# A table more picked by matmul in the last group, and a rearranged loading phase and group 0

## The chip, the cores and the metric

The kernel runs on one core of one Trainium2 chip. The metric is the device time of one execution in microseconds. The core's engines work side by side and meet at semaphores: PE (TensorE) multiplies matrices, DVE (VectorE) and ACT (ScalarE) work elementwise, POOL (GpSimd) here only issues gathers, SP (SyncE) only issues transfers; SP, ACT and POOL each issue transfers from their instruction stream in order.

## The reference

A recommendation tower over 2048 samples, all in float32. Each sample has a dense vector of 128 values and 26 identifiers, one for each of 26 tables with rows of 128 values. Thirteen tables have 1000 rows, the others 1250, 12500 or 125000.

```
e  = stack([tbl_f[ids[:, f]] for f in range(26)], axis=1)        # 2048 x 26 x 128
sd = einsum('bfd,bd->bf', e, dense);  ss = einsum('bfd,bgd->bfg', e, e)
z  = concat([dense, sd, ss[:, upper triangle]], axis=1)          # 128 + 26 + 325
h  = concat([z, dense], axis=1)                                  # 607
h  = max(h @ W_top1 + b_top1, 0); h = max(h @ W_top2 + b_top2, 0)   # 512, 256
y  = h @ W_top3                                                  # 2048 x 1
```

## The kernel before, in words

The batch is cut into 8 groups (g) of 256 samples, each of 2 tiles of 128. A sample has 27 vectors ("slots"): the dense one and 26 table rows. ET holds those of a group, transposed, features on the partitions.

**Two ways to a table row.** Sixteen tables are gathered: for each tile and table POOL issues one indirect transfer (L448) into E, a ring of three tiles, and PE transposes the rows through a bank (L487, `transpose_rows`), in five runs of a tile: slots 0-3, 4-7, 8-11, 12-15 and 16 alone. ACT copies most runs from the bank to ET, DVE copies runs 1 and 3 of a group's second tile (L787). Ten tables of 1000 rows are picked instead: they stay on chip, split into a high part (`table_hi`, made by ACT at L745) and the rest (`table_lo`, made by DVE at L889). For a pick (`pick`, L468) DVE makes a one-hot matrix (eight instructions, `onehot`, L780) from the identifiers that SP loads as `rows`, and PE does 16 matmuls, 8 chunks by the two parts. The one-hots have a ring of three.

**The rest of a group.** PE forms all products of slots by small matmuls, eight units of 16 (`gram`, L505); ACT copies them out (L668); they are written to HBM as `squares` by SP and ACT (L318) and read back as the rows of zT (L332), whose high and low parts feed layer 1 (L537, L543); the dense part of layer 1 (L519), layer 2 (L559, L567) and layer 3 (L579) follow. Each weight is used in a high and a low part too.

**Order.** Nothing is scheduled at run time: each engine runs a list written by hand. On PE a group g is: transposes of the second tile's runs 0 and 1, layer 3 of g-1, gram 0 and 1, run 2, gram 2 and 3, runs 3 and 4, pick 0 of g+1, gram 4 to 7, pick 1, dense part of layer 1, picks 2 to 5, the five runs of the first tile of g+1, picks 6 and 7, layer 1, pick 8, layer 2, pick 9. So every pick for g+1 lies in group g, between its chain of dependent steps. In the last group there is no next group, and PE waits for the way through HBM with filler matmuls.

**The loading phase.** Ahead of group 0 SP loads the ten raw tables through a ring of three slots, each when DVE has made the low part of the table three before it (L382). ACT makes each high part, and also copies picked banks and transposed runs in between. ACT asks for W_top1 (`w1p` and `w1a`, L747, L748) after table 4; both land in E's third tile, so that POOL's gathers for the first tile of group 1 wait for the pieces of `w1p_lo` and for `w1d_lo`. W_top2 and the tail of W_top1 (`w1b`) land in ring slots that are free again. PE's pick k of group 0 waits for `table_lo` k. DVE makes the low parts of all weights before group 0 begins, and the one-hots 0 and 1 of group 1 before it copies the transposed runs.

The other names: `wait_copied` waits until a bank was copied out, `onehot_used` counts finished picks, `w1_done` the pieces of `w1p_lo`, `w1_ready` says that `w1d_lo` is there. `shared` holds the raw ring before group 0 and the gram copies afterwards.

Of the kernel before, what the change touches and what calls it, by code (L numbers as in the profile page):

```python
# [55 lines left out]
VC = 8  # L56
VP = P
PICKED = [f for f in range(NF) if VOCAB[f] == SMALL][:NX]
GATHERED = [f for f in range(NF) if f not in PICKED]
# [31 lines left out]
WEIGHTS_AFTER = 4  # L91
# [9 lines left out]
NPU = len(PICK_UNITS)  # L101

DVE_RUNS = (1, 3)

# [20 lines left out]

def group_uses(g):
    def uses(kind, units, group=g):
        return [(kind, group, u) for u in units]

    more = g + 1 < NGROUP  # L130
    out = uses("T", [NT, NT + 1])
    out += uses("L3", [0], g - 1) if g else []
    out += uses("G", [0, 1]) + uses("T", [NT + 2]) + uses("G", [2, 3])
    out += uses("T", [NT + 3, NT + 4])
    out += uses("PICK", [0], g + 1) if more else []
    out += uses("G", range(4, GUNITS)) + uses("L1", [0, 1])
    if more:
        out += uses("PICK", [1, 2], g + 1) + uses("T", range(NT), g + 1) + uses("PICK", [3], g + 1)
    out += uses("L2", [0, 1])
    out += uses("PICK", [4], g + 1) if more else []  # L140
    return out if more else out + uses("L3", [0])
# [10 lines left out]
def build(nc, dense, idx, rows, gathered_tables, picked_tables, w1p, w1a, w1b, b1, w2, b2, w3,  # L152
          ident_in, vid_in, squares, last_squares, y):
    with ExitStack() as ctx:
# [30 lines left out]
        ones = sb("ones", [P, 1])  # L185
        ident = sb("ident", [P, P])
# [6 lines left out]
        w1_raw = E[:, ETILES - 1, :, :].rearrange("p a b -> p (a b)")  # L193
        w1p_raw = w1_raw[:, 0:len(CHUNK) * H1].rearrange("p (c m) -> p c m", c=len(CHUNK))
        w1a_raw = w1_raw[:, len(CHUNK) * H1:(len(CHUNK) + 1) * H1]
# [22 lines left out]

        hi_ready = sem("hi_ready")
# [101 lines left out]
        def read_pairs(eng, g, reads):  # L321

            eng.wait_ge(squares_written, 16 * WRITES * (g + 1))
            if g:

                eng.wait_ge(z_hi_ready, g)
                eng.wait_ge(z_lo_ready, g)
            else:
                eng.wait_ge(z_cleared, 1)
            cells = squares[g % 2, :, :, :, :].rearrange("j s f p -> (s f) j p")  # L330
# [22 lines left out]
        def _(sync):  # L353
# [51 lines left out]
            def load_next_rows(ns):  # L405
                for n in ns:
                    if n < NX * NGROUP:
                        load_rows(*divmod(n, NX))


            load_next_rows(range(NX, 2 * NX - 1))
            for g in range(NGROUP):
                if g + 2 < NGROUP:
                    load_idx(g + 2)
                    load_dense(g + 2)
                if g < LAST:
                    write_squares(sync, g, (0, 1))
                    read_pairs(sync, g, sync_reads(g))
                load_next_rows(range(NX * (g + 2) - 1, NX * (g + 3) - 1))
# [10 lines left out]
        @block.gpsimd  # L430
        def _(pool):
            for g in range(NGROUP):
                h = g % 2
                pool.wait_ge(idx_loaded[h], g // 2 * 16 + 16)
                for t in range(TILES):
                    tile = TILES * g + t
                    for run, (s, n) in enumerate(TRUNS):
# [15 lines left out]
            for t in range(TILES):  # L453
                read_last_pairs(pool, t, READS[:POOL_READS[t]], half_loaded_pool)
# [3 lines left out]
        def _(pe):  # L458
            def pick(g, k):

                n = NX * g + k
                unit, half = divmod(k, 2)
                pe.wait_ge(onehot_ready, n + 1)
                if half == 0:
                    wait_empty(pe, "PICK", g, unit)
                for c in range(VC):
                    for part in (table_hi, table_lo):
                        last = nc.tensor.matmul(  # L468
                            bank[bank_of(("PICK", g, unit))][:, half * GROUP:(half + 1) * GROUP],
                            part[:, k, c * D:(c + 1) * D], onehot[:, n % RING, c, :],  # L470
                            start=(c == 0 and part is table_hi), stop=(c == VC - 1 and part is table_lo))
                last.then_inc(onehot_used, 1)
# [17 lines left out]
            def gram(g, units):  # L490

                for u in units:
                    t, first = divmod(u, GUNITS // TILES)
                    if first == 0:
                        wait_copied(pe, "T", g, range(NT * t, NT * (t + 1)))
                    if u == 0:
                        wait_copied(pe, "PICK", g, range(NPU))
# [94 lines left out]
            for k in range(NX):  # L592
                pe.wait_ge(lo_ready, k + 1)
                pick(0, k)
                if k == 0:
                    pe.wait_ge(consts_loaded, 16 * 2)
                transpose_rows(0, PROLOGUE_T[k])
            for g in range(NGROUP):
# [14 lines left out]
                if more:  # L613
                    for k in (2, 3, 4, 5):
                        pick(g + 1, k)
                    transpose_rows(g + 1, range(NT))
# [11 lines left out]
                if more:  # L628
                    pick(g + 1, 9)
                else:  # L630
# [4 lines left out]
        def _(act):  # L635
# [9 lines left out]
            def copy_picked(g, unit):  # L645
# [4 lines left out]
                s, n = NG + 1 + ks[0], len(ks)  # L650
# [20 lines left out]
            def group(g, more):  # L671
                copy_rows(g, [NT])
                if g:
                    store_y(g - 1)
                copy_gram(g, [0, 1])
                copy_rows(g, [NT + 2])
                copy_gram(g, [2, 3])
                copy_rows(g, [NT + 4])
# [3 lines left out]
                                     ET[:, :, :, 0].rearrange("d p j -> d j p"), ACT.Copy).then_inc(x_hi_ready, 1)  # L682
                copy_gram(g, range(4, GUNITS))
                if more:
# [5 lines left out]
                    copy_rows(g + 1, range(NT))  # L690
# [9 lines left out]
                if more:  # L700
                    copy_picked(g + 1, 3)

# [14 lines left out]
                if more:  # L717
                    copy_picked(g + 1, 4)
                else:
# [23 lines left out]
            for n in range(NX):  # L743
# [5 lines left out]
                if n == NX - 2:  # L749
# [13 lines left out]
            act.wait_ge(w1d_sum, 1)  # L763
            nc.scalar.activation(w1d_hi[:, :], w1a_raw, ACT.Copy).then_inc(w1_hi_ready, 1)
            act.wait_ge(w2_ready, 1)
            act.wait_ge(lo_ready, NX)
# [5 lines left out]
        def _(dve):  # L772
# [16 lines left out]
            def group(g, more):  # L789
# [18 lines left out]
                last.then_inc(x_lo_ready, 1)  # L808
                onehots([3, 4, 5, 6, 7, 8, 9])
# [43 lines left out]
                if ahead:  # L853
                    make_onehot(g + 2, 0)

# [25 lines left out]
            def low_w1(c):  # L881

                nc.vector.tensor_tensor(w1p_lo[:, c, :], w1p_raw[:, c, :], w1p_hi[:, c, :].bitcast(F32),
                                        op=ALU.subtract).then_inc(w1_done, 1)

# [6 lines left out]

            for n in range(RING):
                make_onehot(0, n)
            low_table(0)
            low_table(1)
            make_onehot(0, RING)
            for n in range(2, RING + 1):
                low_table(n)
            for n in range(RING + 1, NX):  # L900
                if n == NX - 1:

                    dve.wait_ge(w1_hi_ready, 1)
                    low_w1(0)
                make_onehot(0, n)
                low_table(n)

# [6 lines left out]
            low_w1(1)  # L914
            low_w1(2)
            dve.wait_ge(w1d_sum, 1)
            dve.wait_ge(w1_hi_ready, 2)
            nc.vector.tensor_tensor(w1d_lo[:, :], w1a_raw, w1d_hi[:, :].bitcast(F32),
                                    op=ALU.subtract).then_inc(w1_ready, 1)
# [58 lines left out]
```

## Time and profile before

| | us |
|---|---|
| median of 3 runs (lowest, highest) | 359.36 (358.54, 359.36) |
| the profiled execution's own time | 359.72 |
| its span in the trace | 357.9 |
| busy in it: PE, DVE, POOL, ACT | 327.8, 270.5, 251.9, 140.4 |

The span runs from the first to the last recorded instruction; 1.8 us of the execution's own time lie outside it. An engine's busy time leaves out waiting and the issuing of transfers. POOL's busy time is rough: its gathers start every 1.25 us, with 0.94 us counted as busy in each.

### The profile page before, as it was taken

The page shows a single profiled execution, that of the slowest core. Times are in us where ns is not written, and L with a number is a line of the kernel's source. Part 1 is how long each engine was busy: PE and PEld are TensorE (multiplying, and loading weights), DVE is VectorE, ACT ScalarE, POOL GpSimd, SP SyncE. Part 2 cuts the span into 40 slices and gives each one's busy share as a digit, 9 for nine tenths or more (in the row PEclk, how much of TensorE's full clock was granted, in tenths as well). Part 3 has the DMA queues.
Part 4 walks back from the last instruction along what each step waited for, and adds up shares of the span by engine and source line. Part 5 has one row for each costly group of instructions (what it writes and reads, how often), then busy time and mean ns, then how long its engine had stood idle before and what let it go on. Part 6 is the DMA issues. An engine that isn't in the chain of part 4 may idle for free.

```text
span 357.9 us, 10525 instructions
## 1 busy us (share of the span) xinstructions
PE 327.8 (92%) x4256; PEld 316.0 (88%) x4256; DVE 270.5 (76%) x785; ACT 140.4 (39%) x238; POOL 251.9 (70%) x267
## 2 busy tenths in 40 slices
PE   0386678999999999999999999999999999999996
PEld 0385668999899999999999999999999989999895
DVE  4789999797679786988679768879679767973113
ACT  1345644152534244153525263243525253434402
POOL 5777777777777777777777777777777777775210
PEclk9999999999999999999999999999999999999999
DMA  5989666665364554587266735486367735421320
GB/s 125 275 254 314 222 103 140 177 120 117 84 165 120 93 122 104 162 99 126 76 176 125 122 87 136 126 98 127 79 177 111 126 85 146 113 60 46 92 41 0
DMA packets 42722, 45.38 MB, mean 127 GB/s; under 512 B 22623, under 2 KB 35650, under 8 KB 42674
## 3 DMA queue, kind: packets, MB, share of 16 engines
q1 hardware_dynamic: 28548, 23.05, 32.7%
q0 software_dynamic: 8416, 16.89, 18.4%
q10 hardware_dynamic: 5710, 4.76, 4.5%
q8 instruction: 34, 0.56, 0.7%
q14 instruction: 14, 0.11, 0.1%
HBM read 38.47 MB, written 6.20 MB: 125 GB/s over the span
## 4 chain that ended last, share of the span: by engine, by line
PE 78%; DVE 11%; DMA 6%; issue 2%; ACT 2%; SPq 1%; ACTq 0%; DVEq 0%
PE bank_E L468 37%; PE bank_G L505 15%; DVE onehot L780 8%; PE bank_H L537 6%; PE bank_T L487 4%; PE bank_G L559 4%; PE bank_H L543 3%; PE bank_H L519 3%; DMA shared<-in_tbl 2%; PE bank_G L567 2%; PE bank_H L487 2%; PE bank_G L487 1%; DVE table_lo L889 1%; DMA ident<-in_ident 1%; PE bank_T L579 1%
## 5 line engine op out<-in xcount | busy, mean ns | idle before, releaser
L448 POOL DMA_INDIRECT E<-in_tbl,idx x256 | 247.5, 967 | 80.2 <-issue 77.5
L780 DVE TENSOR_SCALAR onehot<-rows,vid 128x256 fp32r<-128x256 int32 x640 | 200.0, 386 | 24.4 <-PE bank_E L468 19.8
L468 PE MATMUL bank_E<-onehot,table_hi 128*128 128x256 f32 x640 | 160.2, 289 | 24.3 <-DVE table_lo L889 24.0
L468 PE MATMUL bank_E<-onehot,table_lo 128*128 128x256 f32 x640 | 157.4, 285 | 0.0
L468 PEld LDWEIGHTS bank_E<-onehot,table_hi 128*128 128x128 f32 x640 | 124.1, 194 | 26.1 <-DVE table_lo L889 25.5
L468 PEld LDWEIGHTS bank_E<-onehot,table_lo 128*128 128x128 f32 x640 | 124.2, 194 | 0.2 <-issue 0.2
L651 ACT ACTIVATE ET<-bank_E 128x512 f32<-128x512 f32 x40 | 32.9, 822 | 98.6 <-PE bank_E L468 95.6
L505 PEld LDWEIGHTS bank_G<-ET 128*54 128x54 f32 x2048 | 53.9, 130 | 8.3 <-issue 6.3
L505 PE MATMUL bank_G<-ET 128*54 128x54 f32 x2048 | 57.0, 214 | 2.4 <-DVE ET L787 1.9
L668 ACT ACTIVATE shared<-bank_G 119x432 f32<-119x432 f32 x64 | 34.0, 532 | 34.5 <-PE bank_G L505 27.7
L840 DVE TENSOR_SCALAR bank_H<-bank_H,b_sb 128x256 f32<-128x256 f32 x32 | 13.3, 486 | 19.0 <-PE bank_H L543 19.0
L537 PE MATMUL bank_H<-zT_hi,w1p_hi 128*128 128x256 f32 (+1 forms) x96 | 23.0, 281 | 0.4 <-ACT zT_hi L698 0.4
L537 PE MATMUL bank_H<-zT_hi,w1p_lo 128*128 128x256 f32 (+1 forms) x96 | 22.9, 280 | 0.0
L787 DVE COPY ET<-bank_T 128x512 f32<-128x512 f32 x8 | 5.5, 692 | 22.3 <-PE bank_T L487 22.3
L487 PE MATMUL bank_T<-ident,E 128*128 128x128 f32 x128 | 20.1, 280 | 0.0
L642 ACT ACTIVATE ET<-bank_T 128x512 f32<-128x512 f32 (+1 forms) x32 | 19.1, 632 | 2.4 <-PE bank_T L487 2.1
L537 PEld LDWEIGHTS bank_H<-zT_hi,w1p_hi 128*128 128x128 f32 (+1 forms) x96 | 18.1, 188 | 0.6 <-issue 0.6
L537 PEld LDWEIGHTS bank_H<-zT_hi,w1p_lo 128*128 128x128 f32 (+1 forms) x96 | 18.2, 189 | 0.0
L559 PE MATMUL bank_G<-h1T_hi,w_hi 128*128 128x256 f32 x64 | 15.6, 283 | 0.4 <-issue 0.3
L706 ACT ACTIVATE h1T_hi<-bank_H,b_sb 128x256 fp32r<-128x256 f32 x16 | 6.7, 471 | 23.3 <-PE bank_H L543 23.3
L559 PE MATMUL bank_G<-h1T_hi,w_lo 128*128 128x256 f32 x64 | 15.4, 281 | 0.0
L487 PEld LDWEIGHTS bank_T<-ident,E 128*128 128x128 f32 x128 | 14.2, 140 | 0.9
(62 smaller groups left out, 291.4 us busy)
## 6 DMA issues: line engine op xcount, KB each, us to landing
rows<-in_rows SPq DMA_DIRECT2D x80, 128.0 KB
shared<-in_tbl SPq DMA_DIRECT2D x10, 512.0 KB, 6.8
E<-in_tbl,idx POOLq DMA_INDIRECT x256
squares<-shared ACTq DMA_DIRECT2D x14, 189.0 KB
squares<-shared SPq DMA_DIRECT2D x14, 189.0 KB
zT<-squares SPq DMA_DIRECT2D x56, 26.0 KB
dense<-in_dense SPq DMA_DIRECT2D x8, 128.0 KB
E<-in_w1p ACTq DMA_DIRECT2D x1, 768.0 KB, 7.6
```

The costliest lines, as they stand in the source:

```text
L448: pool.indirect_dma_start(out=E[:, tile % ETILES, table, :], out_offset=None, in_=gathered_tables[table], in_offset=bass.IndirectOffsetOnA ...
L468: last = nc.tensor.matmul(bank[bank_of(("PICK", g, unit))][:, half * GROUP:(half + 1) * GROUP], part[:, k, c * D:(c + 1) * D], onehot[:, n ...
L487: last = nc.tensor.transpose(bank[b][:, k * P:(k + 1) * P], src, ident[:, :])
L505: last = nc.tensor.matmul(bank[b][r0:r0 + PROWS, k * PROWS:(k + 1) * PROWS], pair, pair, start=True, stop=True, tile_position=(0, r0))
L519: nc.tensor.matmul(l1_out(m), w[:, m * P:(m + 1) * P], x[:, :], start=(m % 2 == 0 and n == 0), stop=False)
L537: nc.tensor.matmul(l1_out(m), w[0:n, c, m * P:(m + 1) * P], zT_hi[0:n, c, :], start=False, stop=False)
L559: nc.tensor.matmul(bank[bank_of(("L2", g, u))][:, 0:GROUP], w[:, c, u * P:(u + 1) * P], h1T_hi[:, c, :], start=(c == 0 and w is w2_hi), st ...
L642: nc.scalar.activation(et_slots(u), t_rows(g, u), ACT.Copy).then_inc(bank_empty[bank_of(("T", g, u))], 1)
L651: nc.scalar.activation(ET[:, :, :, s:s + n], bank[b][:, 0:n * GROUP].rearrange("d (f j p) -> d p j f", f=n, j=NJ), ACT.Copy).then_inc(bank ...
L668: nc.scalar.activation(out, bank[b][0:ROWS, 0:UNIT_P * PROWS].rearrange("m (k c) -> m c k", k=UNIT_P), ACT.Copy).then_inc(bank_empty[b], 1)
L780: last = nc.vector.tensor_scalar(onehot[:, n % RING, c, :], rows_sb[n % ROWRING][:, :], vid[:, c:c + 1], None, op0=ALU.is_equal)
L840: last = nc.vector.tensor_scalar(l1_out(m), l1_out(m), b1_sb[:, m:m + 1], 0.0, op0=ALU.add, op1=ALU.max)
```

## The change

Three things are changed together.

1. **Loading phase.** SP asks for raw table 0 ahead of the identifiers of pick 1. DVE alternates one-hot and low part, one one-hot ahead, instead of three one-hots first. A pick does its 8 high matmuls, then its 8 low ones (in all groups), and in group 0 waits for each part by itself. W_top1 is asked for after table 7, not 4; its high part is made after table 9, not between 8's and 9's; `w1p` moves to tables 4 to 15 of E's third tile and `w1a` to zT, so the first three gathers of that tile wait for nothing and the later ones for pieces of `w1p_lo`. All of `w1p_lo` comes after `w2_lo` and the sum w1a + w1b.
2. **Group 0.** `w1d_hi` and `w1d_lo` are made inside group 0, after x_hi and x_lo. DVE makes one-hot 1 of group 1 after its two copies, not before, and one-hot 2 after `w1d_lo`. PE does pick 0 of group 1 between runs 3 and 4 of the second tile.
3. **Last group.** An eleventh table of 1000 rows (23) is gathered in groups 0 to 6 and picked in the last one. SP loads it in group 6, behind the identifiers of the tenth, into E's second tile; ACT and DVE split it over `table_hi` 0 and `table_lo` 0; DVE makes one more one-hot, PE does 16 more matmuls after pick 9, ACT one more copy. Two gathers, two transposes and two 128x128 copies of the last group go.

```diff
+GATHERED = [f for f in range(NF) if f not in PICKED and f != EXTRA] + [EXTRA]
-WEIGHTS_AFTER = 4
+WEIGHTS_AFTER = 7
+W1_TABLE = 4
+AHEAD_FROM = 2
+PICK_UNITS.append([NX])
+def turned(g, t):
+    return range(NT * t, NT * (t + 1) - (g == LAST))
...
             load_rows(0, 0)
+            load_raw(0)
             load_rows(0, 1)
-            load_raw(0)
+            load_raw(1)
             load_rows(0, 2)
-            load_raw(1)
...
+                    if g + 1 == LAST:
+                        load_next_rows([NX * NGROUP - 1])
+                        wait_full(sync, "T", g, 2 * NT - 1)
+                        sync.dma_start(extra_raw, gathered_extra.rearrange("(p c) d -> p (c d)", c=VC)
+                                       ).then_inc(extra_loaded, 16)
...
-                        if tile == ETILES - 1:
-                            pool.wait_ge(w1_done, min((s + n - 2) // (H1 // D) + 1, len(CHUNK)))
-                            if (s + n - 2) // (H1 // D) == len(CHUNK):
-                                pool.wait_ge(w1_ready, 1)
+                        pieces = min(len(CHUNK), (s + n - 2 - W1_TABLE) // (H1 // D) + 1)
+                        if tile == ETILES - 1 and pieces:
+                            pool.wait_ge(w1_done, pieces)
...
+                if k == NX:
+                    pe.wait_ge(extra_lo_ready, 1)
-                for c in range(VC):
-                    for part in (table_hi, table_lo):
+                for part, ready in ((table_hi, hi_ready), (table_lo, lo_ready)):
+                    if g == 0:
+                        pe.wait_ge(ready, k + 1)
+                    for c in range(VC):
...
-                transpose_rows(g, (NT + 3, NT + 4))
+                units = turned(g, 1)[3:]
+                transpose_rows(g, units if g else units[:1])
                 if more:
                     pick(g + 1, 0)
+                if g == 0:
+                    transpose_rows(g, units[1:])
...
                     pick(g + 1, 9)
+                    if g + 1 == LAST:
+                        pick(LAST, NX)
...
+                if g == 0:
+                    nc.scalar.activation(w1d_hi[:, :], w1a_raw, ACT.Copy).then_inc(w1_hi_ready, 1)
...
+                    if g + 1 == LAST:
+                        act.wait_ge(extra_loaded, 16)
+                        act.wait_ge(onehot_used, picked(LAST, 0))
+                        nc.scalar.activation(table_hi[:, 0, :], extra_raw, ACT.Copy).then_inc(extra_hi_ready, 1)
...
-                if n == NX - 2:
+                if n == NX - 1:
                     act.wait_ge(w1a_loaded, 16 * 2)
                     nc.scalar.activation(w1p_hi[:, :, :], w1p_raw[:, :, :], ACT.Copy).then_inc(w1_hi_ready, 1)
...
-                onehots([1])
+                if g:
+                    onehots([1])
                 for run in DVE_RUNS:
                     copy_rows(g, run)
-                onehots([2])
+                onehots([2] if g else [1])
...
+                if g == 0:
+                    dve.wait_ge(w1d_sum, 1)
+                    dve.wait_ge(w1_hi_ready, 2)
+                    nc.vector.tensor_tensor(w1d_lo[:, :], w1a_raw, w1d_hi[:, :].bitcast(F32),
+                                            op=ALU.subtract).then_inc(w1_ready, 1)
+                    onehots([2])
...
+                elif more:
+                    dve.wait_ge(extra_hi_ready, 1)
+                    nc.vector.tensor_tensor(table_lo[:, 0, :], extra_raw, table_hi[:, 0, :].bitcast(F32),
+                                            op=ALU.subtract).then_inc(extra_lo_ready, 1)
+                    make_onehot(LAST, NX)
...
+            for n in range(AHEAD_FROM):
                 make_onehot(0, n)
                 low_table(n)
+            make_onehot(0, AHEAD_FROM)
+            for n in range(AHEAD_FROM, NX):
+                if n + 1 < NX:
+                    make_onehot(0, n + 1)
+                low_table(n)
```

## Rows read from the trace of the kernel before

**Rows 1.** The chain of waits, in order of time: start us, us, what.
```profile
28.02 8.85 DMA shared<-in_tbl
...
45.82 1.28 DVE table_lo L889
...
56.18 1.21 DVE ET L787 x2
57.39 0.97 issue
58.36 3.44 PE bank_G L505 x127
...
62.09 2.07 PE bank_E L468 x16
...
81.78 1.43 PE bank_H L543 x12
...
324.85 1.92 PE bank_E L468 x16
```

**Rows 2.** A group's stretch: length, busy time of each engine, clock, DMA share, GB/s.
```profile
249.26:288.53 39.27, 39.27 (x526) 38.19 (x528) 31.82 (x97) 15.84 (x28) 29.72 (x32) 1.00 0.62 121
```

**Rows 3.** The timeline of DVE: start us, us, instruction.
```profile
5.78 7.44 DVE L780 TENSOR_SCALAR onehot<-rows,vid 128x256 fp32r<-128x256 int32 x24 [3.94 <-DMA ident<-in_ident]
...
30.35 1.27 DVE L889 TENSOR_TENSOR table_lo<-shared,table_hi 128x1024 fp32r<-128x1024 f32 x1
...
47.01 1.22 DVE L909 TENSOR_TENSOR w_lo<-shared,w_hi 128x1024 fp32r<-128x1024 f32 x1
...
48.75 1.32 DVE L883 TENSOR_TENSOR w1p_lo<-E,w1p_hi 128x512 fp32r<-128x512 f32 x2
...
51.32 4.86 DVE L780 TENSOR_SCALAR onehot<-rows,vid 128x256 fp32r<-128x256 int32 x16
...
79.83 1.08 DVE L815 TENSOR_TENSOR zT_lo<-zT,zT_hi 128x256 fp32r<-128x256 f32 x3
...
321.85 1.29 DVE L833 TENSOR_TENSOR h1T_lo<-bank_H,h1T_hi 128x512 fp32r<-128x512 f32 x2
```

**Rows 4.** The timeline of ACT.
```profile
9.40 1.06 ACT L745 ACTIVATE table_hi<-shared 128x1024 fp32r<-128x1024 f32 x1 [3.30 <-DMA shared<-in_tbl]
...
40.25 1.47 ACT L752 ACTIVATE w1p_hi<-E 128x1536 fp32r<-128x1536 f32 x1
...
55.42 0.45 ACT L642 ACTIVATE ET<-bank_H 128x128 f32<-128x128 f32 x1 [0.15 <-PE bank_H L487]
```

**Rows 5.** Transfers by line: size, median us from issue to landing.
```profile
shared<-in_tbl SPq DMA_DIRECT2D x10, 512.0 KB, 6.8
...
E<-in_w1p ACTq DMA_DIRECT2D x1, 768.0 KB, 7.6
...
E<-in_w1a ACTq DMA_DIRECT2D x1, 256.0 KB, 9.8
```

**Rows 6.** The timeline of the issuing queues of ACT and SP.
```profile
25.02 0.39 ACTq L747 DMA_DIRECT2D E<-in_w1p  x1
...
62.47 0.79 SPq L318 DMA_DIRECT2D squares<-shared  x2
...
73.57 25.70 SPq L375 DMA_DIRECT2D rows<-in_rows  x10
```

**Rows 7.** The timeline of POOL, late in group 6; the second is its last gather.
```profile
305.97 0.94 POOL L448 DMA_INDIRECT E<-in_tbl,idx  x1 [0.30 <-issue]
...
327.21 0.94 POOL L448 DMA_INDIRECT E<-in_tbl,idx  x1 [0.30 <-issue]
```

**Rows 8.** The timeline of PE: runs 2 and 3 of the last group's first tile.
```profile
310.86 1.04 PE L487 MATMUL bank_G<-ident,E 128*128 128x128 f32 x8
```

**Rows 9.** Stretches behind POOL's last gather, with the columns of rows 2.
```profile
329.00:329.25 0.25, 0.25 (x19) 0.25 (x16) 0.00 (x0) 0.10 (x1) 0.00 (x0) 1.00 0.39 98
329.25:329.50 0.25, 0.25 (x19) 0.25 (x16) 0.00 (x0) 0.25 (x1) 0.00 (x0) 1.00 0.03 4
```

More of the change, by code:

```diff
@@ L58 @@
 PICKED = [f for f in range(NF) if VOCAB[f] == SMALL][:NX]
-GATHERED = [f for f in range(NF) if f not in PICKED]
+EXTRA = [f for f in range(NF) if VOCAB[f] == SMALL][NX]
+GATHERED = [f for f in range(NF) if f not in PICKED and f != EXTRA] + [EXTRA]
 NG = len(GATHERED)
@@ L130, in group_uses @@
     more = g + 1 < NGROUP
+    full = NT if more else NT - 1
     out = uses("T", [NT, NT + 1])
@@ L133, in group_uses @@
     out += uses("G", [0, 1]) + uses("T", [NT + 2]) + uses("G", [2, 3])
-    out += uses("T", [NT + 3, NT + 4])
+    out += uses("T", range(NT + 3, NT + full))
     out += uses("PICK", [0], g + 1) if more else []
@@ L137, in group_uses @@
     if more:
-        out += uses("PICK", [1, 2], g + 1) + uses("T", range(NT), g + 1) + uses("PICK", [3], g + 1)
+        out += uses("PICK", [1, 2], g + 1) + uses("T", turned(g + 1, 0), g + 1) + uses("PICK", [3], g + 1)
     out += uses("L2", [0, 1])
-    out += uses("PICK", [4], g + 1) if more else []
+    out += uses("PICK", [4] if g + 1 < LAST else [4, NPU], g + 1) if more else []
     return out if more else out + uses("L3", [0])
@@ L149, with build @@
                for n, use in enumerate(USES)}
-def build(nc, dense, idx, rows, gathered_tables, picked_tables, w1p, w1a, w1b, b1, w2, b2, w3,
+def build(nc, dense, idx, rows, gathered_tables, picked_tables, gathered_extra, w1p, w1a, w1b, b1, w2, b2, w3,
           ident_in, vid_in, squares, last_squares, y):
@@ L418, in _ @@
                     read_pairs(sync, g, sync_reads(g))
-                load_next_rows(range(NX * (g + 2) - 1, NX * (g + 3) - 1))
+                    if g + 1 == LAST:
[3 more added lines that the diff above has]
+                                       ).then_inc(extra_loaded, 16)
+                load_next_rows(n for n in range(NX * (g + 2) - 1, NX * (g + 3) - 1) if n != NX * NGROUP - 1)
             write_last_squares(sync, 0, range(NJ))
@@ L436, in _ @@
                     tile = TILES * g + t
-                    for run, (s, n) in enumerate(TRUNS):
-                        if tile == ETILES - 1:
-                            pool.wait_ge(w1_done, min((s + n - 2) // (H1 // D) + 1, len(CHUNK)))
-                            if (s + n - 2) // (H1 // D) == len(CHUNK):
-                                pool.wait_ge(w1_ready, 1)
+                    for run, (s, n) in enumerate(TRUNS[:len(turned(g, t))]):
+                        pieces = min(len(CHUNK), (s + n - 2 - W1_TABLE) // (H1 // D) + 1)
+                        if tile == ETILES - 1 and pieces:
+                            pool.wait_ge(w1_done, pieces)
                         if tile >= ETILES:
@@ L494, in gram @@
                     if first == 0:
-                        wait_copied(pe, "T", g, range(NT * t, NT * (t + 1)))
+                        wait_copied(pe, "T", g, turned(g, t))
                     if u == 0:
-                        wait_copied(pe, "PICK", g, range(NPU))
+                        wait_copied(pe, "PICK", g, range(NPU + (g == LAST)))
                     wait_empty(pe, "G", g, u)
@@ L592, in _ @@
             for k in range(NX):
-                pe.wait_ge(lo_ready, k + 1)
                 pick(0, k)
@@ L615, in _ @@
                         pick(g + 1, k)
-                    transpose_rows(g + 1, range(NT))
+                    transpose_rows(g + 1, turned(g + 1, 0))
                     for k in (6, 7):
@@ L674, in group @@
                     store_y(g - 1)
+                else:
+                    act.wait_ge(w2_ready, 1)
+                    act.wait_ge(w1d_sum, 1)
+                    act.wait_ge(lo_ready, NX)
                 copy_gram(g, [0, 1])
@@ L689, in group @@
                     copy_picked(g + 1, 2)
-                    copy_rows(g + 1, range(NT))
+                    copy_rows(g + 1, turned(g + 1, 0))
                     act.wait_ge(z_loaded, 16 * len(READS) * (g + 1))
@@ L762, in _ @@
             copy_rows(0, PROLOGUE_T[NX - 1])
[L763 to L766, printed above, removed]
             for g in range(NGROUP):
@@ L913, in _ @@
             nc.vector.tensor_tensor(w1a_raw, w1a_raw, w1b_raw, op=ALU.add).then_inc(w1d_sum, 1)
[L914 to L919, printed above, removed]
+            dve.wait_ge(w1_hi_ready, 1)
+            for c in range(len(CHUNK)):
+                nc.vector.tensor_tensor(w1p_lo[:, c, :], w1p_raw[:, c, :], w1p_hi[:, c, :].bitcast(F32),
+                                        op=ALU.subtract).then_inc(w1_done, 1)
             make_onehot(1, 0)
@@ L946 @@
         "idx": np.ascontiguousarray(ids[:, GATHERED]).reshape(BATCH // P, P, NG),
-        "rows": np.ascontiguousarray(ids[:, PICKED].T.reshape(NX, NGROUP, TILES, NJ, NQ).transpose(0, 1, 3, 2, 4)
-                                     ).reshape(1, NX, BATCH),
+        "rows": np.ascontiguousarray(ids[:, PICKED + [EXTRA]].T.reshape(NX + 1, NGROUP, TILES, NJ, NQ)
+                                     .transpose(0, 1, 3, 2, 4)).reshape(1, NX + 1, BATCH),
         "w1p": w1p,
@@ L961 @@
         host[f"tbl_{f}"] = np.ascontiguousarray(inputs[f"tbl_{f}"])
-    for f in PICKED:
+    for f in PICKED + [EXTRA]:
         padded = np.zeros((VP * VC, D), np.float32)
```

36 lines of the change are left out of this document (17 added, 19 removed).

## Prediction

> **What bounds the kernel now.** I read the busy shares first, then a group's stretch, then the chain, then each engine's timeline up to group 0. From group 1 on the kernel is PE: in the stretch of one group PE is busy 39.27 of 39.27 us, DVE 31.82 [rows 2]. The chain gives the same picture: from 62.09 nearly everything in it is PE [rows 1]. So a saving counts only if it lets PE begin pick 1 of group 1 (62.09) earlier and nothing takes it back, and any matmul added to a group costs its full time. Ahead of 62.09 the chain runs through DVE's low parts and one-hots, ACT, and raw tables that land late (8.85 us for one) [rows 1]. The last link is DVE: two copies end at 57.39, and gram 4 starts at 58.36 [rows 1].
>
> POOL is nearly a second bound. A gather starts every 1.25 us; 32 make 40 us, more than PE's 39.3, and the last of all starts at 327.21 [rows 2, 7]. PE cannot be much earlier than the gathers.
>
> All times below are in the profiled execution: 359.72 us, of which 357.9 is span; it lies 0.36 above the median of 359.36. I work out a difference and put it on the median.
>
> **The loading phase.** I follow DVE. One-hots of eight instructions cost 2.45 (7.44 for 24, 4.86 for 16), a low part 1.2 to 1.27 [rows 3]. After the change table 0's high part, which waited for its raw table until 9.40 [rows 4], comes perhaps 0.5 earlier, since one transfer of identifiers less goes ahead: 8.9 + 1.06 + 1.2 gives low part 0 at 11.2. Then 3.7 a table: low part 4 at about 28.3, 6 at 35.7, 8 at 43. PE's picks fit in between even at the rate of the first ones.
>
> Raw table 7 is asked for when low part 4 is done, 28.3, and takes 6.8 (the median) [rows 5], so ACT asks for W_top1 near 35, where before it did at 25.02 [rows 6]. W_top1's second transfer then took 9.8 [rows 5] beside raw tables; now raw 8, raw 9 and W_top2 are beside it, as many bytes. It lands near 45, with bounds from 42 (the first one's 7.6 less what a thinner stream saves) to 47.5. Raw 9, asked for at 35.7, takes between 6.8 and 8.85 [rows 1, 5]: it lands at 42.5 to 44.5, its high part is there by 43.6 to 45.6. Call X the later of the two; I take 45.0, between them.
>
> What follows X is a fixed string. ACT: `w1p_hi` 1.47 [rows 4], `w2_hi` as long as a table's high part, 1.06: X + 2.6. DVE waits there: `w2_lo` 1.15, the sum 0.6, three pieces of `w1p_lo` 1.9 (1.32 for two), one-hot 0 of group 1 2.45 [rows 3]: X + 8.7. PE does pick 0 (1.92 [rows 1]), then the transpose of slot 16, and ACT's copy of it, 0.45 [rows 4], with 0.4 of handing over: gram 4 starts at X + 11.6. DVE's two copies (1.2 [rows 1]) end before that, under the pick. Before, it was 58.36 [rows 1]. **Gain G = 46.8 - X, 1.8 us at X = 45.0.** Group 0's own grams 0 to 3 need the copy of picks 8 and 9, which stands behind `w2_hi` on ACT: X + 3.4, ahead of what they are needed for. The 0.97 between DVE's copies and gram 4 [rows 1] no row explains; I count it as gone; if it returns, G loses up to 0.7.
>
> `w1d_hi` and `w1d_lo` (0.6 each) and one-hots 1 and 2 now come under gram 4 to 7 and pick 1, some 5.4 us of PE [rows 1]; one-hot 2 ends at X + 16, PE wants it at X + 17: hidden. But it is nearer the edge than before.
>
> **What is late next.** *Gathers.* The last group's first tile needs, for run 3, the gather that starts at 305.97 and is done at 306.91 [rows 7]. How long till it lands: POOL's last gather ends at 328.15, and traffic has ceased by 329.25 to 329.50 [rows 7, 9], so 1.3 us. PE transposes run 3 in the second half of the stretch from 310.86, at 311.3 [rows 8]. Slack 3.1 us: G above that is lost. POOL itself does not move: the first gather that waits for `w1p_lo` finds it at X + 5, as early as it comes to it. The Trainium skill ("DMA: Bandwidth & Descriptors", section "Anatomy of one DMA") gives a transfer issued by GpSimd a fixed cost of about 2.0 us; With it the slack would be 2.4: the sum stays, since G is 1.8, and only the best case shrinks by 0.7. The row decides for 1.3 as far as traffic goes; when the semaphore fires no row shows.
>
> *The way through HBM in group 0.* SP puts its half of the squares out only after the identifiers that wait for one-hot 2 of group 1, and two more transfers: X + 17.9, so 62.9 against 62.47 [rows 6], while PE is 1.8 earlier. Before, the reads were out at 73.57, and from there to the end of zT's low part (79.83 + 1.08) it took 7.3 us, through the tenth identifiers' landing and their one-hot [rows 3, 6]. PE wants it at 81.78 [rows 1], so the slack was 0.9; now 0.9 - 1.8 - 0.4 = -1.3. Against it, ACT's half now leaves some 2 us ahead of SP's, and SP's shares the queues with less. The cost is between 0 and 1.3; I take 0.3, nearer none, since half the bytes are then already there.
>
> *High matmuls ahead of low ones.* Same count, same operands. In group 0, the last pick ends 1 us after its low part instead of 2.2 (45.82 + 1.28 to 49.35 was before [rows 1] with a copy's wait); that is under ACT's string above. In later groups nothing: between -0.1 and 0.1 a group.
>
> **The last group.** The added pick is 16 matmuls, 1.92 us [rows 1], in a stretch in which PE has no gap [rows 2]: on the path in full. Its operands: DVE is free at 323.1 [rows 3], then 1.2 + 2.45 gives 326.8, and PE comes to it at 324.85 + 1.92 = 326.77 [rows 1, 3]: a stall of 0.1, up to 0.5. The raw table, asked for near 311, lands at 318 by the 6.8 of the crowded loading phase [rows 5]; ACT's high part, 1.06, is done at 319, ahead of its next work. Price 0, up to 1.5 if it lands at 321. One transpose of slot 16 in the first tile goes (-0.1), the second tile's was under DVE's copy (0); two gathers go, on POOL's side, which only removes the one gather that would have been even tighter than run 3's.
>
> **The sum.** -1.8 + 0.3 + 1.92 + 0.1 - 0.1 = +0.4 us. Two changes that cancel. With the chance that X is a little earlier than taken I state 359.6, which is 359.36 + 0.2 (own range 358.4 to 360.4).
>
> **Rivals.** *1, late weights (slower).* W_top1 is asked for 10 us later and ACT does its high part ahead of everything that group 0 needs. If it lands after 46, X + 11.6 is past 57.6, G is under 0.8 and the sum above +1.2; at 47.5 G is -0.7 and the time 359.36 + 0.7 + 0.3 + 1.9 = 362.3; in the middle 361.0. For: its 9.8 us, and a loading phase in which tables were 8.85 under way. Against: the traffic that made them late was W_top1's own. Chance 0.23.
>
> *2, the loading phase gives all it can (faster).* Raw 9 and W_top1 land by 43: G = 3.8, cut to 3.1 by the gathers. Sum -3.1 + 1.9 = -1.2: 358.2. For: the raw ring has slack when W_top1 is out of its way, and 7.6 from 35 is 42.6. Against: both must be early, and zT's way must not bind. POOL could also run earlier than in this trace. Chance 0.22.
>
> *3, zT's way binds in full.* PE stalls 1.3 ahead of layer 1's low part in group 0: sum +1.4, 360.8. Speaking for it: the same string of identifiers, one-hot and low part on every group's edge. Chance 0.06.
>
> *4, the high-first order or the extra table do not do what they say*, a stall elsewhere: inside the range.
>
> **How the numbers follow.** Forecast 0.49, rivals 0.23, 0.22, 0.06. What this kernel's measurement can tell from no change is 0.3%, 1.08 us: below 358.28 faster, above 360.44 slower. Faster 0.21 (rival 2 sits at that edge, a few executions of the forecast fall under it), same 0.50, slower 0.29 (rivals 1 and 3). The range takes both: 357.8 to 361.6.
>
> **What the profile after would show.** Gram 4 of group 0 at 56.6 and pick 1 of group 1 at 60.3; DVE idle 1 to 2 us ahead of `w2_lo`, released by ACT; W_top1's second transfer near 10 us; PE's stretch of a group unchanged at 39.3; in group 6 a pick after pick 9 with a gap of 0.1 ahead; no wait of PE for E. The forecast is wrong if pick 1 of group 1 starts before 59 or after 61.3, if PE shows waits for gathers or for zT's parts, or if the last group begins other than 1.9 later in its frame.

## The result and the profile after

The changed kernel takes 360.71 us (median of 9), the kernel before 359.44 (9 runs on the same chip): ratio 1.0041, 95% interval 1.0027 to 1.0055. It is slower by 1.3 us: inside the stated range of 357.8 to 361.6, outside the 358.4 to 360.4 that the prediction gave to its forecast alone, and just beyond the 0.3% up to which "no change" was forecast as the likeliest. Both profiled executions lie near their medians, 360.68 and 359.72; the 0.96 us between them is what the rows below account for.

The chain of waits of the changed kernel, with the columns of [rows 1]:

```profile
53.12 0.43 ACT ET L682
53.55 3.72 issue
57.27 4.88 PE bank_G L540 x126
62.14 2.11 PE bank_E L503 x16
...
323.87 4.09 PE bank_E L503 x32
327.96 0.87 PE bank_H L522 x8
```

Pick 1 of group 1 starts at 62.14; before, at 62.09 [rows 1]. That is later than the 61.3 which the prediction named as a sign of being wrong. So the whole rearrangement of the loading phase and of group 0 brought nothing to PE. The step ahead of it did come early: ACT's last copy ends at 53.55, 3.8 us before the copies that released gram 4 in [rows 1]. Then come 3.72 us of "issue", time in which PE waits for nothing that the profile shows, and gram 4 to 7 take 4.88 instead of 3.44. At the other end the last two picks of group 6 take 4.09; one took 1.92 [rows 1].

PE's weight loads, from its timeline, show that no semaphore holds it:

```profile
53.59 0.12 PEld L540 LDWEIGHTS bank_G<-ET 128*54 128x54 f32 x1 [0.74 <-ACT ET L682]
57.27 4.74 PEld L540 LDWEIGHTS bank_G<-ET 128*54 128x54 f32 x127 [3.55 <-issue]
```

The first weight load of gram 4 starts 0.05 behind ACT's copy, so every wait ahead of gram 4 was over at 53.59. The second one, for which nothing more has to be waited for, starts 3.7 us later, and with it the first matmul.

Stretches of the changed kernel (columns of [rows 2]; the last three are the granted clock, the busy share of the transfer engines and the GB/s they moved):

```profile
51.00:52.00 1.00, 1.00 (x11) 1.00 (x10) 0.90 (x3) 0.05 (x1) 0.69 (x2) 1.00 0.99 66
52.00:53.00 1.00, 1.00 (x10) 0.84 (x8) 1.00 (x5) 0.00 (x0) 0.69 (x2) 1.00 1.18 88
...
58.00:59.00 1.00, 1.00 (x28) 1.00 (x26) 1.00 (x4) 0.00 (x0) 0.84 (x1) 0.50 0.63 180
```

Two things stand there. The transfer engines are fully busy and move only 66 to 88 GB/s; in the kernel before, from 31 to 36, a share of 1.03 to 1.07 went with 364 to 416 (in packets of 2.3 KB in the mean, here of 1 KB). And behind the gap the clock is 0.50, the lower of its two levels (1.2 GHz), while gram 4 to 7 run: 1.4 us more.

The queues of the changed kernel from 54 to 55 (packets, MB, share of 16 engines):

```profile
q1 hardware_dynamic: 74, 0.06, 54.9%
q0 software_dynamic: 60, 0.14, 41.4%
q8 instruction: 1, 0.02, 6.1%
```

Queue q8 carries packets of kind "instruction", 34 of 16 KB in the execution. One such block starts to arrive in the quarter of a us from 54.75 on, and PE goes on at 57.27. (All times of blocks are given so, by the start of their quarter.) In the kernel before, a block came at 55.75, and PE went on at 58.36, behind the 0.97 that [rows 1] left unexplained. The Trainium skill ("Runtime: NRT & Kernel Launch", section "Instruction fetch mechanics") says that a sequencer fetches its instructions in blocks of 16 KiB, 256 instructions, over a DMA queue of its own while it executes; the 16 KB packets agree, and PE's some 8500 matmuls and weight loads would fill 33 such blocks. It also says that this is hidden by the rate at which instructions are issued; here it is not.

The steps of the prediction that came earlier than forecast, from ACT's timeline and the transfers by line:

```profile
7.20 1.06 ACT L799 ACTIVATE table_hi<-shared 128x1024 fp32r<-128x1024 f32 x1 [2.34 <-DMA shared<-in_tbl]
...
32.11 0.39 ACTq L801 DMA_DIRECT2D E<-in_w1p  x1
...
41.25 1.47 ACT L806 ACTIVATE w1p_hi<-E 128x1536 fp32r<-128x1536 f32 x1
43.04 1.06 ACT L814 ACTIVATE w_hi<-shared 128x1024 fp32r<-128x1024 f32 x1 [0.31 <-DMA shared<-in_w]
```
```profile
shared<-in_tbl SPq DMA_DIRECT2D x10, 512.0 KB, 5.9
E<-in_w1p ACTq DMA_DIRECT2D x1, 768.0 KB, 5.6
...
zT<-in_w1a ACTq DMA_DIRECT2D x1, 256.0 KB, 6.0
```

The first high part begins at 7.20, not 9.40 [rows 4]; W_top1's second transfer took 6.0, not 9.8 [rows 5]. So `w1p_hi` begins at 41.25.

### The profile page after: what moved, and what is told of

Its sections match the earlier page's. It is cut to its first block, busy times and chain, and to the rows that moved or that the text cites. A ratio compares the mean times of both kernels' runs of the same rounds, so it can differ in the third digit from the quotient of the medians.

```text
span 358.9 us, 10561 instructions
## 1 busy us (share of the span) xinstructions
PE 331.9 (92%) x4270; PEld 320.1 (89%) x4270; DVE 274.9 (77%) x794; ACT 142.0 (40%) x238; POOL 249.6 (70%) x265
## 4 chain that ended last, share of the span: by engine, by line
PE 83%; DVE 9%; DMA 3%; issue 2%; ACT 1%; SPq 1%; ACTq 0%
PE bank_E L503 39%; PE bank_G L540 16%; PE bank_H L572 6%; DVE onehot L830 6%; PE bank_T L522 5%; PE bank_G L594 4%; PE bank_H L578 3%; PE bank_H L554 3%; DVE table_lo L946 3%; PE bank_H L522 2%; PE bank_G L602 2%; PE bank_G L522 2%; DMA shared<-in_tbl 2%; PE bank_T L614 1%; DMA last_squares<-shared 1%
## 5 line engine op out<-in xcount | busy, mean ns | idle before, releaser
L830 DVE TENSOR_SCALAR onehot<-rows,vid 128x256 fp32r<-128x256 int32 x648 | 203.1, 386 | 23.9 <-PE bank_E L503 19.0
L503 PE MATMUL bank_E<-onehot,table_hi 128*128 128x256 f32 x648 | 94.3, 289 | 11.0 <-ACT table_hi L799 11.0
L503 PE MATMUL bank_E<-onehot,table_lo 128*128 128x256 f32 x648 | 93.1, 287 | 7.5 <-DVE table_lo L946 7.5
L503 PEld LDWEIGHTS bank_E<-onehot,table_hi 128*128 128x128 f32 x648 | 84.1, 193 | 12.0 <-DVE onehot L830 8.6
L503 PEld LDWEIGHTS bank_E<-onehot,table_lo 128*128 128x128 f32 x648 | 85.0, 195 | 8.7 <-DVE table_lo L946 8.7
L691 ACT ACTIVATE ET<-bank_E 128x512 f32<-128x512 f32 (+1 forms) x41 | 33.7, 822 | 95.3 <-PE bank_E L503 95.3
L540 PEld LDWEIGHTS bank_G<-ET 128*54 128x54 f32 x2048 | 55.1, 133 | 11.4 <-issue 9.7
L540 PE MATMUL bank_G<-ET 128*54 128x54 f32 x2048 | 58.2, 217 | 5.5 <-issue 4.2
```

The source lines that it names most:

```text
L503: last = nc.tensor.matmul(bank[bank_of(("PICK", g, unit))][:, half * GROUP:(half + 1) * GROUP], part[:, k % NX, c * D:(c + 1) * D], onehot ...
L540: last = nc.tensor.matmul(bank[b][r0:r0 + PROWS, k * PROWS:(k + 1) * PROWS], pair, pair, start=True, stop=True, tile_position=(0, r0))
L691: nc.scalar.activation(ET[:, :, :, s:s + n], bank[b][:, 0:n * GROUP].rearrange("d (f j p) -> d p j f", f=n, j=NJ), ACT.Copy).then_inc(bank ...
L830: last = nc.vector.tensor_scalar(onehot[:, n % RING, c, :], rows_sb[n % ROWRING][:, :], vid[:, c:c + 1], None, op0=ALU.is_equal)
```

## Experiments

The reading to be tested: PE's gap is its instructions arriving late, behind loads of identifiers. SP has six of these out from 42.3 on (picks 0 to 5 of group 1), each 128 KB that all partitions read from one row of 1 KB in HBM. Every ratio below is to the kernel before, run beside it on the same chip; the chips differ between experiments, so ratios compare better than times.

**The eleventh pick out.** In the changed kernel:

```diff
-    return range(NT * t, NT * (t + 1) - (g == LAST))
+    return range(NT * t, NT * (t + 1))
...
-                    if g + 1 == LAST:
-                        pick(LAST, NX)
```
and likewise without its load, its two parts, its one-hot and its copy.

> The changed kernel without its third part: table 23 is gathered in all eight groups, no eleventh pick. Theory: the added pick costs its 16 matmuls, 1.9 us, and its small stall, and the loading phase brings almost nothing because PE stands idle ahead of gram 4 of group 0; then this one is 1.7 to 2.1 us faster than the changed kernel, near 358.7 (0.998 of before). Rival: the pick was needed, since the gathers of the last group bind without it; then this one is within 0.5 us of the changed kernel and PE shows a wait for E in group 6 or 7.

Measured: 358.87 us, ratio to before 0.9989 (0.9973 to 1.0005). Against the changed kernel's 1.0041 the pick costs 0.52%, 1.9 us, as expected. What is left, the two rearrangements, is worth nothing that can be told from noise: the gap is there (3.99 in the chain), a block of instructions arrives at 55.0. (The profiled execution took 360.99, 2.1 above the median; its rows serve for the gap alone.)

**Identifiers held back**, in the changed kernel, in it without the eleventh pick, and in the kernel before:

```diff
-                    sync.wait_ge(onehot_ready, n - ROWRING + 1)
+                    sync.wait_ge(onehot_ready, {12: 10, 13: 12, 14: 12, 15: 12}.get(n, n - ROWRING + 1))
```

> The changed kernel, with SP holding back the identifiers of picks 2 to 5 of group 1 (the first until one-hot 9 is made, the other three until one-hot 1 of group 1 is), so that not six loads of 128 KB stand in the queues while PE does grams 0 to 3 of group 0. Theory: PE's idle time of 3.7 us ahead of gram 4, in which it waits for nothing visible, is its instructions coming late through transfer engines that these loads keep busy; then gram 4 starts near 54, the half clock behind the gap is gone as well, pick 1 of group 1 starts near 58, and the time is 2.5 to 4 us below the changed kernel's: 357 to 358. Rival: the gap has to do with something else (a semaphore, the place in the program): then it stays at 3 to 4 us and the time at 360.7.

> Both edits of the two kernels before it: no eleventh pick, and identifiers held back. Theory: the two gains add up unless the gathers bind: 2.5 to 4 plus 1.9 below the changed kernel, of which PE's waits for the first tile's slot 16 in groups 6 and 7 take up to 1.5: 355.5 to 357. If the gathers bind as far as their slack in the trace of before says (some 2.4 us for slot 16), PE shows waits for E there and the time is 357 at the least.

> The kernel before, with the same identifiers held back and nothing else. Theory: its own unexplained 0.97 us ahead of gram 4 of group 0 is the same wait for instructions: it goes, 0.7 to 1 us, and the time is near 358.6. Rival: it stays, and the time is 359.4.

Measured: 362.28 us (1.0074, 1.0051 to 1.0098), 360.44 (1.0029, 1.0012 to 1.0046), 364.63 (1.0140, 1.0108 to 1.0173). The gap ahead of gram 4 went in all three, as the theory said, and all three times were missed, by 3.4 to 6.0 us. In the first, gram 4 starts at once:

```profile
53.44 3.45 PE L540 MATMUL bank_G<-ET 128*54 128x54 f32 x128 [0.51 <-ACT ET L682]
```

The block came at 48.5 and the clock stayed at the upper level. But the loads that were held now go out from 54 on, ahead of and beside the squares. The same kernel's chain, further on:

```profile
61.04 1.23 SPq L339
62.27 0.05 issue
62.32 8.44 DMA squares<-shared
...
73.47 0.78 ACT ET L691
74.25 0.51 ACT ET L682
74.76 0.14 issue
74.90 0.45 PE bank_T L522
```

SP's half of the squares stands behind identifiers 6 to 8, and takes 8.44 us to land. ACT waits for it before it issues its reads, and with ACT's stream its copies of the picked banks and of the transposed runs; PE waits 4.7 us for a bank. In the kernel before the held loads struck PE's next block of instructions:

```profile
PE bank_E L468 <- issue: 5.2, 1, 5.2
```

That is its list of waits from 40 to 70: 5.2 us ahead of pick 1 instead of 0.97 ahead of gram 4. The place fits the reading. In the kernels with a gap ahead of gram 4, PE stops behind the first weight load of gram 4; here it stops behind the first weight load of pick 1. Between the two places lie the 128 matmuls and 128 weight loads of gram 4 to 7, 256 instructions, one block. And the loads taken out of one stretch were paid for in another.

**Two held instead of four, and the squares ahead.**

```diff
+                    sync.wait_ge(onehot_ready, {14: 12, 15: 12}.get(n, n - ROWRING + 1))
...
-            load_next_rows(range(NX, 2 * NX - 1))
+            load_next_rows(range(NX, 16))
             for g in range(NGROUP):
+                if g == 0:
+                    write_squares(sync, g, (0, 1))
+                    load_next_rows(range(16, 2 * NX - 1))
```

> The changed kernel without the eleventh pick, with two edits on SP: the identifiers of picks 4 and 5 of group 1 are held until its one-hot 1 is made (those of picks 2 and 3 are not), and SP's half of group 0's squares goes out ahead of the identifiers of picks 6 to 8 and of the next group's identifiers and dense rows. Theory: four loads instead of six are through the queues by 49, so PE's instructions come in time and gram 4 starts near 53.5; and the squares go out at 57 to 58 instead of 61 to 64, so neither ACT's copies nor layer 1 wait. Then pick 1 of group 1 starts near 57, PE waits for the gathers of slot 16 in group 5, 6 or 7, and the time is 355.8 to 357.2. Rival: the bytes bind wherever they stand, and the gap only moves, to PE's instructions or to zT: 358.5 or more.

> The same two edits on SP in the changed kernel with its eleventh pick. Theory: the pick costs its 1.9 us less the wait for slot 16 of the last group's first tile, which it removes: 0.5 to 2 us above the kernel without it. Rival: where PE runs ahead of the gathers, the pick pays for itself: equal or below.

> The changed kernel without the eleventh pick, with only the second edit: squares of group 0 ahead of identifiers 6 to 8, nothing held back. Theory: the gap ahead of gram 4 stays at 3.5 to 4.5 us, as six loads are out again; the time is that of the kernel without the eleventh pick, 358.9, within 0.5. Rival: it was the way through HBM that set the time and not PE's gap: 357.5 or below.

Measured: without the eleventh pick 356.00 us, ratio 0.9907 (0.9890 to 0.9925); with it 356.50, 0.9923 (0.9904 to 0.9941); with the second edit only 358.91, 0.9998 (0.9977 to 1.0019). The first and the third differ in nothing but the two loads held: the block comes at 50.75 instead of 54.75, the gap ahead of gram 4 is nothing instead of 3.7 us, the time 2.9 us less. And now PE waits for gathers, once at 70 us and once in group 6. Its waits in the first of these kernels behind 66 us:

```profile
PE bank_G L535 <- DVE ET L823: 0.9, 1, 0.9
PE bank_G L517 <- DMA E<-in_tbl,idx: 0.5, 1, 0.5
PE bank_T L517 <- DMA E<-in_tbl,idx: 0.5, 1, 0.5
```

**One held**, else as before: the dose between.

> The fastest kernel so far, with only the identifiers of pick 5 of group 1 held: five loads are out instead of four. PE's block of instructions came at 50.75 behind four, at 54.75 behind six and at 48.5 behind three. Theory: it comes behind the loads, so here at 52 to 53.3; gram 4 starts at 54 to 55.7 and the time is 356 to 357.8. Rival: the last two loads together do it by some threshold: at 50.75 or at 54.75.

Measured: 356.18 us, 0.9914 (0.9893 to 0.9935). The block comes at 52.25, and PE's timeline has

```profile
54.85 4.99 PE L535 MATMUL bank_G<-ET 128*54 128x54 f32 x128 [2.10 <-issue]
```

With all kernels on one scale, read in quarters of a us:

| loads out | block starts to arrive at | PE idle by "issue" ahead of gram 4 |
|---|---|---|
| 3 | 48.5 and 49.0 | none |
| 4 | 50.75 (two kernels) | none |
| 5 | 52.25 | 2.1 |
| 6 | 54.75, 54.75 and 55.0 | 4.2, 4.2 and 4.5 |

PE's own steps up to there stand within 0.4 us of each other in all of them, so here it isn't PE's progress that sets when the block comes. Each load is worth 1.5 to 2.5 us of it. The packets' own times say more: with 3, 4 and 5 loads out, and with 6 in the kernel with squares ahead, the block begins within 0.3 us of the last packet of these loads. Where a seventh load is asked for at 50.3 (the changed kernel, and it without the pick), the block comes as early as without it. Only in the kernel before with identifiers held is SP's queue empty for longer, from 50.1 on: there the block begins at 52.2, and PE itself is over 4 us later than in the others. And wherever there is a gap, in these kernels or in the kernel before, PE goes on 2.3 to 2.7 us after the block begins to arrive. (The idle time counts 0.5 us of waiting for ACT's copy with it.)

**More loads of the kind.** The kernel before, with two and a half more behind those of pick 2.

> The kernel before, with two and a half loads more of the same kind (128 KB, one row of identifiers to all partitions) put behind those of pick 2 of group 1; nobody uses what they bring. Theory: PE's instructions stand behind them, so the gap of 0.97 ahead of gram 4 of group 0 grows to 3 to 5 us with a stretch of half clock behind it, and the time to 362 to 365. Rival: the gap in the changed kernel was due to the place of pick 0 or of the last transpose, not to traffic: here the gap stays near 1 and the time within 1 us of 359.4.

Measured: 358.87 us, 0.9998 (0.9982 to 1.0015): the theory missed, and the rival's numbers came. (Its reason, the place of pick 0 or of the transpose, is ruled out elsewhere: holding two loads, or copying what they read, closes the gap and leaves PE's list as it is.) The block comes at 55.75, as before, and

```profile
58.71 3.44 PE L511 MATMUL bank_G<-ET 128*54 128x54 f32 x128 [0.16 <-issue]
```

the gap is smaller, since PE got there later (`w1d_hi` was late in this execution, and the clock low from 48 to 52). The added loads read rows of group 0 and land in zT, and they cost next to nothing. From 48 to 52 SP's queue carried, in the kernel before and below it in this one (packets, MB, share):

```profile
q1 hardware_dynamic: 315, 0.29, 62.9%
q1 hardware_dynamic: 685, 0.61, 65.3%
```

So it is not how many loads or bytes wait that counts. It may be from where they read: all packets of a load read one kilobyte, and the rows in question lie 8 KB apart. (That each load reads one kilobyte can't be all of it, since the added ones do so too.) The place was put to the test by itself:

**Sixteen copies of the identifiers** in HBM, each eight partitions reading a copy of their own (16 sets of 8, not eighths, as the expectation has it); the order of all instructions as in the changed kernel without the eleventh pick.

```diff
-                               rows[:, k, g * GROUP:(g + 1) * GROUP].to_broadcast([P, GROUP])
+                               rows[:, k:k + 1, g * GROUP:(g + 1) * GROUP].to_broadcast([16, P // 16, GROUP])
```

> The changed kernel without the eleventh pick, and with the identifiers held in HBM 16 times over, so that each eighth of the partitions reads a copy of its own instead of all 128 reading one row; the order of everything is unchanged. Theory: six loads of identifiers take 10 us (43 to 53) because all their packets read the same kilobyte, and PE's block of instructions comes behind them; with copies they are through in 3 to 4 us, the block comes before 51, gram 4 starts near 53.6, and the time is 356 to 357.2. Rival: bytes or packets count and not where they are read: the block comes at 54.8, the gap stays at 3.7 and the time at 358.9.

Measured: 355.71 us, 0.9910 (0.9885 to 0.9936), 0.3 below the expected range. Six loads are out and nothing is held, and yet the block comes at 48.75 and gram 4 starts at 53.95 with no "issue" ahead. The six loads are through in 6.5 us, not in the 3 to 4 expected; with one copy and squares ahead they take 12.4. The stretches of the kernel with one copy, and below them of the one with sixteen:

```profile
46.00:49.00 3.00, 2.70 (x82) 2.50 (x84) 3.00 (x8) 1.77 (x4) 2.09 (x4) 1.00 0.70 90
49.00:52.00 3.00, 3.00 (x72) 2.94 (x69) 2.78 (x8) 1.48 (x3) 2.39 (x3) 1.00 0.77 70
```
```profile
46.00:49.00 3.00, 2.67 (x80) 2.43 (x81) 3.00 (x7) 1.78 (x5) 2.38 (x2) 1.00 0.67 186
49.00:52.00 3.00, 2.95 (x73) 2.65 (x68) 3.00 (x10) 1.55 (x3) 2.14 (x3) 1.00 0.17 48
```

The same busy share moves twice the bytes, and by 49 SP's queue is empty, where with one copy the transfer engines are at 0.77 and 70 GB/s from 49 to 52. So it was the loads, and where they read, not their size. A load that is alone (the last two of the execution) also gains: its 128 packets take 0.7 to 1.0 us with sixteen copies, 1.6 to 1.9 with one. What the runs do not separate is the kilobyte that the packets of one load share and the neighbourhood that the rows of several loads share; copies change both, and the added loads of the run before speak against the first alone.

**Copies with the other two edits, without and with the eleventh pick.**

> The same copies with the two edits on SP of the fastest kernel so far (identifiers 4 and 5 held, squares ahead). Theory: the gap is gone in both, and behind it the gathers bind, so copies add little: 355.3 to 356.2, with PE's wait for the gathers of groups 5 to 7 at 1 us or more. Rival: the copies speed up zT's way in every group: below 355.3.

> The kernel before this one with the eleventh pick. Theory: PE is held by the gathers, so that the pick's 1.9 us are partly paid by one gather less: within 0.8 us above the one without. Rival: with PE held by 2 us or more the pick pays in full: below the one without it by 0.3 or more.

Measured: 354.95 us, 0.9895 (0.9863 to 0.9926), and 356.35, 0.9934 (0.9909 to 0.9959). Both expectations were missed: the first time lies 0.35 below its range, where the rival (a faster way for zT in every group) had put it, though by its ratio it is no different from the copies alone; the second lies 1.4 above the first, not within 0.8. PE waits 1.0 us for the gathers in the first, 1.1 in the second. The first is the fastest kernel of this study by its median, but its interval overlaps those of the copies alone and of the split loads alone. By the ratios the eleventh pick costs 0.6 us with split loads and 1.4 with copies as well, against 1.9 where no gather binds, but in both pairs the intervals of the two ratios overlap. That the gather which the pick removes pays for part of it is therefore not shown; with the pick PE still waits for one in group 5, 1.3 and 1.1 us. In no pair is the kernel with the pick the faster one.

## Why the prediction was right in the time and wrong in its way

It said 359.6 and "two changes that cancel". Measured is 360.71. That this lies inside the range is in part luck: the first of the two changes is itself made of two large parts that I did not see, a loading phase 3.7 us quicker than taken and a gap that took all of it back. They cancel by chance, and only the width given to the rivals takes in the result.

- **X, the time at which table 9's high part and W_top1 are there.** Taken as 45.0, it is 41.3. This term was mis-sized by 3.7 us: I took W_top1's 9.8 us and a raw table's 6.8 us over from the crowded phase before; they took 6.0 and 5.9, and the request went out at 32.1 instead of 35. My sentence that as many bytes were beside it did not hold: three raw tables were under way beside W_top1 in the kernel before, two here. That this is why both were quicker was not tested.
- **The fixed string, X + 11.6.** 52.9 by the sum; PE was released at 53.59. Right within 0.7. Without the gap G would have been 58.36 - 53.59 = 4.8.
- **The 0.97 of issue.** "No row explains; I count it as gone; if it returns, G loses up to 0.7." This is the step that failed. It was the tail of a wait that gets longer the earlier PE comes: the block of instructions came at 55.75 before and at 54.75 after the change. The gap took 3.7 and the lower clock behind it 1.4; 0.3 of "issue" ahead of pick 1 went away; G was 4.8 - 3.7 - 1.4 + 0.3, by the rows -0.05 instead of 1.8.
- **zT's way**: 0.3 taken, nothing found: PE shows no wait there. At G = 0 it was not put to the test; the kernels with identifiers held showed that this way does bind when SP's half goes out late.
- **Gathers**: no wait in the changed kernel. The slack of 3.1 held two errors that work against each other. The landing was taken as 1.3 us after POOL is done with a gather, and the kernels in which PE waits for one show when it lands. In the kernel with sixteen copies (chain, then POOL's last gather):

```profile
304.25 3.04 DMA E<-in_tbl,idx
...
324.23 0.94 POOL L471 DMA_INDIRECT E<-in_tbl,idx  x1 [0.30 <-issue]
```

  3.04 less POOL's 0.94 is 2.1; in the four others it is 1.6 to 2.4. The fixed cost of about 2.0 us that the Trainium skill gives ("DMA: Bandwidth & Descriptors", section "Anatomy of one DMA"), and that the prediction set against the 1.3, is the nearer one. And "POOL itself does not move" failed: its last gather starts at 324.23 here and at 327.21 in [rows 7]. So PE, 5.6 us earlier than before at slot 16 of the last group's first tile, waited only 1.0.
- **The eleventh pick**: 1.92 + 0.1 on the path. Two picks took 4.09, so 2.17, and by the ratios 1.9. DVE's timeline shows where the stall comes from, as worked out:

```profile
322.07 1.21 DVE L914 TENSOR_TENSOR table_lo<-E,table_hi 128x1024 fp32r<-128x1024 f32 x1
323.21 2.52 DVE L830 TENSOR_SCALAR onehot<-rows,vid 128x256 fp32r<-128x256 int32 x8
```

The one-hot is ready at 325.7, and PE's weight loads show 0.2 of waiting for it. The answer to DVE's 321.85 in [rows 3] stands 1 us earlier here for another reason: groups 1 to 6 took 1.03 us less in this execution. In the kernel before, PE waited 0.2 for zT's low part in one of these groups and 0.3 by "issue"; what took the rest is not found, and two single executions can differ by as much. The two profiles then differ by 0.05 - 1.03 + 2.17 - 0.23 (the last group) = 0.96.

Of the rivals, the first gave the right sign by the wrong mechanism (W_top1 was early, not late), and the second was right that the loading phase had much to give. None named the supply of instructions.

**What stays open**: why the block of instructions waits for these loads, in the queue's order or in memory, and what in their sources makes them slow; the trace does not show which engine carries which packet. That the packets of q8 are PE's instructions is inferred from their kind, size and number, from PE going on 2.3 to 2.7 us after one, and from the 256 instructions between the two places where it stopped. And the kernel before was not run with sixteen copies, so how much of the 1% is the rearrangement's and how much the copies' is not known; the gap that copies could take from it is 0.97.

## What to carry to other kernels

An unexplained "issue" gap in a chain is not noise to be counted as gone: look at what the queues carry at that moment, instructions among it, before the engine is made to arrive earlier. The loads that here fanned one small row out to all partitions were slow and held back PE's instructions; try spreading their source or their times, and keep them away from stretches in which PE runs through many small instructions. And of two parts of a change, measure each alone: here one cost 1.9 us, and the other was worth nothing until the loads behind it were spread or held, and some 3 us together with that.

## What the runs showed of the hardware

- PE can stand idle for want of instructions, as far as these traces tell: 1.6 to 5.2 us in five of the kernels. In the changed kernel the transfer engines were 0.89 to 1.18 busy from 51 to 57. The small matmuls run through 128 instructions in 1.74 us (64 matmuls and 64 weight loads).
- The loads of identifiers, whose packets all read one kilobyte of HBM, ran at 62 to 92 packets a us on SP's queue (49 to 53 in the changed kernel), at a busy share of up to 1.18; read from 16 copies, twice the bytes went through at the same share. Three added loads of the same shape from other rows passed beside them at little cost.
- Behind the gap the granted clock was 0.52, 0.50, 0.50 and 0.77 in the four us from 57 on, all of them full of matmuls from 57.27; behind the gap of 2.1 us it was 0.65 in the mean of 55 to 58. Behind the 0.97 of the kernel before it stayed at 1.00. So the gap of 3.7 cost 1.4 more than its length.
